# Self attention with its maxima turned one batch ahead, and its scores on two halves of the array

### What is the reference?

```python
def _attn(q, k, v):
    scale = 1.0 / math.sqrt(HEAD_DIM)
    scores = jnp.einsum('bqhd,bkhd->bhqk', q, k) * scale
    w = jax.nn.softmax(scores, axis=-1)
    out = jnp.einsum('bhqk,bkhd->bqhd', w, v)
    B, Lq = (out.shape[0], out.shape[1])
    return out.reshape(B, Lq, D_MODEL)

xn = _adaln(x, noise_emb, ln1_w, ln1_b)
q, k, v = jnp.split(xn @ qkv_w.T, 3, axis=-1)
sa = _attn(_rope(q), _rope(k), v) @ sa_out_w.T      # heads split as above
x = x + sa
```

### What does the change do?

`self_turn`, the turn of the maxima, becomes a step of its own and runs one batch ahead: batch n's turn stands between the scores and the row product of batch n - 1. The order on TensorE for batch n is now scores of n, turn of n + 1, row product of n, value sums of n - 1, maxima of n + 2; before it was turn of n, maxima of n + 1, scores of n, value sums of n - 1, row product of n. ScalarE copies the row of n + 1 ahead of the exponential of n. On VectorE the maxima of n + 2 are reduced after the spread of n + 2 and the copy of the sums of n - 1. The scores of a half of the columns use only the 64 dimensions in which that half is not zero, and the two halves alternate. In cross attention the copy of the values waits for the tiles that it overwrites, no longer for all tiles of two batches before.

```diff
-            def self_batch(n, first=False, more=True):
+            def self_turn(n):
+                pe.wait_ge(sa_max, n.count(1, 1))
+                if n.base % NB:
+                    pe.wait_ge(sa_row, n.count(2))
                 for half in range(2):
-                    if half == 0:
-                        pe.wait_ge(sa_max, n.count(1, 1))
                     for u in range(4 * half, min(U, 4 * half + 4)):
                         last = mm(ps[96:97, 6 + half, (u % 4) * P:(u % 4 + 1) * P], nmax[:, u:u + 1], ident16[:], start=True, stop=True)
                     last.then_inc(sa_t, 1)
...
+            def self_scores(n):
+                e = n.parity
+                at = n.tokens()
+                keys = slice(at.start, at.start + P)
+                high, low = [q[e][:, :, :].rearrange("p h q -> p (h q)") for q in (qsh, qsl)]
+                for k, (left, right) in enumerate(((khs, high), (khs, low), (kls, high))):
+                    if k == 1:
+                        pe.wait_ge(sa_qsl, n.count(1, 1))
+                    for half in range(2):
+                        dims = slice(half * P // 2, (half + 1) * P // 2)
+                        last = mm(ps[:, 2 * e + half, 0:2 * GQ], left[dims, keys], right[dims, half * 2 * GQ:(half + 1) * 2 * GQ], start=k == 0, stop=False)
+                last.then_inc(sa_s, 1)
+
+            def self_batch(n):
+                at = n.base % NB
+                self_scores(n)
+                if at < NB - 1:
+                    self_turn(n.plus(1))
+                self_shift(n)
+                if at:
+                    self_sum(n.plus(-1))
+                if at < NB - 2:
+                    self_max(n.plus(2))
...
                 self_max(n)
-                self_batch(n, first=True)
...
+                self_turn(n)
+                self_max(n.plus(1))
+                for i in range(NB):
+                    self_batch(n.plus(i))
...
 # ScalarE
+                self_row(n)
+                for i in range(NB):
+                    if i < NB - 1:
+                        self_row(n.plus(i + 1))
+                    self_exp(n.plus(i))
...
 # ScalarE, values in cross attention
                 if n.base >= 2:
-                    act.wait_ge(av_sum, n.count(KT, -KT))
+                    act.wait_ge(av_sum, n.plus(-2).count(KT, 4 * p + 4))
...
 # VectorE
             def self_max(n):
                 dve.wait_ge(sa_m, n.count(1, 1))
+                if n.base % NB:
+                    dve.wait_ge(sa_t, n.count(2))
...
+            def self_batch(n):
+                at = n.base % NB
+                if at < NB - 2:
                     dve.wait_ge(sa_s, n.count(1, 2))
                     spread_self(n.plus(2))
-                if not first:
+                if at:
                     copy_sums(n.plus(-1))
+                if at < NB - 2:
+                    self_max(n.plus(2))
```

More of the change, by code:

```diff
@@ L589, in self_sum @@
                 e = n.parity
+                pe.wait_ge(sa_exp, n.count(1, 1))
+                pe.wait_ge(sa_vpair, n.count(1, 1))
+                pe.wait_ge(sa_o, n.count(1, 1))
                 for t in range(4):
@@ L596, in self_sum @@
                 last.then_inc(sa_av, 1)
-            def self_batch(n, first=False, more=True):
-                e = n.parity
+            def self_turn(n):
+                pe.wait_ge(sa_max, n.count(1, 1))
+                if n.base % NB:
+                    pe.wait_ge(sa_row, n.count(2))
                 for half in range(2):
-                    if half == 0:
-                        pe.wait_ge(sa_max, n.count(1, 1))
                     for u in range(4 * half, min(U, 4 * half + 4)):
@@ L606, in self_batch, with self_shift @@
                     last.then_inc(sa_t, 1)
[L607 to L625, removed]
-                if not first:
-                    self_sum(n.plus(-1))
+            def self_shift(n):
+                e = n.parity
                 pe.wait_ge(sa_row, n.count(2, 2))
@@ L641, in self_attention @@
                 self_max(n)
-                self_batch(n, first=True)
[L643 to L646, removed]
+                self_turn(n)
+                self_max(n.plus(1))
+                for i in range(NB):
+                    self_batch(n.plus(i))
                 last = n.plus(NB - 1)
-                pe.wait_ge(sa_exp, last.count(1, 1))
-                pe.wait_ge(sa_vpair, last.count(1, 1))
-                pe.wait_ge(sa_o, last.count(1, 1))
                 self_sum(last)
@@ L1004, in project_self, with self_row @@
                     A(heads[:, :, :, 0:DH], ps[0:NQ, 5 + half, :].rearrange("p (t h c) -> p t h c", t=4, c=DH), ACT.Copy).then_inc(sa_v_ready, 1)
-            def self_batch(n):
-                e = n.parity
-                row = qdst[e][96:97, :, :, :].rearrange("p j h q -> p (j h q)")
+            def self_row(n):
+                row = qdst[n.parity][96:97, :, :, :].rearrange("p j h q -> p (j h q)")
                 for half in range(2):
@@ L1013, in self_batch, with self_exp @@
                     A(row[:, cols], ps[96:97, 6 + half, 0:cols.stop - cols.start], ACT.Copy).then_inc(sa_row, 1)
+            def self_exp(n):
+                e = n.parity
                 act.wait_ge(sa_shift, n.count(1, 1))
@@ L1017, in self_attention @@
             def self_attention(layer):
-                a = layer - 1
+                n = Batch(NB * (layer - 1))
                 project_self(layer)
[L1020 to L1024, removed]
+                self_row(n)
[3 more added lines that the diff above has]
+                    self_exp(n.plus(i))
                 first_keys(layer, 1)
@@ L1307, in copy_sums @@
                 nc.vector.tensor_copy(osums[:, :, n.tokens()], ps[:, 4, 0:NBLK * NQ].rearrange("p (c q) -> p c q", q=NQ)).then_inc(sa_o, 1)
-            def self_batch(n, first=False, more=True):
-                self_max(n.plus(1))
-                if more:
+            def self_batch(n):
+                at = n.base % NB
+                if at < NB - 2:
                     dve.wait_ge(sa_s, n.count(1, 2))
                     spread_self(n.plus(2))
-                if not first:
+                if at:
                     copy_sums(n.plus(-1))
+                if at < NB - 2:
+                    self_max(n.plus(2))
             def self_attention(layer):
@@ L1322, in self_attention @@
                 spread_self(n)
-                dve.wait_ge(sa_s, n.count(1, 1))
                 spread_self(n.plus(1))
                 self_max(n)
[L1326 to L1332, removed]
+                self_max(n.plus(1))
+                for i in range(NB):
+                    self_batch(n.plus(i))
                 copy_sums(n.plus(NB - 1))
```

### What did one profiled run look like?

The page is one execution under the profiler, slowest core; times in us unless marked ns, Lnnn a source line. Parts: engine busy times, 40 slices in busy tenths (PEclk is TensorE's granted clock), DMA queues, the critical chain, the costliest instruction groups (busy, mean ns, idle before and its releaser), DMA issues.

```text
span 1013.9 us, 22915 instructions
## 1 busy us (share of the span) xinstructions
PE 866.4 (85%) x9792; PEld 531.0 (52%) x9792; DVE 615.1 (61%) x1155; ACT 480.3 (47%) x682; POOL 466.4 (46%) x352
## 2 busy tenths in 40 slices
PE   3866778798699999998797999999889879999996
PEld 1444553443166666665442666666544336666663
DVE  5767637644966676752647666665343476666652
ACT  1243433241155555564442666666454226666653
POOL 4624224553727777740335265554124045556500
PEclk9877778979789999999997999999898779999999
DMA  5555433110202221151202033225110102322210
GB/s 166 223 149 167 137 150 129 23 24 1 76 2 78 77 78 48 47 188 42 47 1 76 9 103 97 73 47 178 59 46 1 45 31 49 107 78 48 70 26 10
DMA packets 33165, 76.14 MB, mean 75 GB/s; under 512 B 5576, under 2 KB 17960, under 8 KB 32424
## 3 DMA queue, kind: packets, MB, share of 16 engines
q1 hardware_dynamic: 31912, 68.53, 24.0%
q0 software_dynamic: 1152, 6.14, 1.6%
HBM read 40.64 MB, written 6.37 MB: 46 GB/s over the span
## 4 chain that ended last, share of the span: by engine, by line
PE 60%; DVE 27%; ACT 6%; DMA 4%; issue 3%; POOL 0%; DVEq 0%; ACTq 0%; SPq 0%; POOLq 0%
DVE partmax L1364 14%; PE ps L762 9%; PE ps L751 7%; PE ps L433 6%; PE ps L719 5%; PE ps L435 4%; PE ps L434 4%; DMA val<-in_ctxN 4%; PE ps L766 3%; PE ps L556 2%; PE ps L779 2%; PE ps L864 1%; ACT val L1046 1%; PE ps L726 1%; PE ps L591 1%
## 5 line engine op out<-in xcount | busy, mean ns | idle before, releaser
L1364 DVE TENSOR_REDUCE partmax<-ps 128x1 f32<-128x500 f32 x504 | 307.6, 671 | 90.5 <-PE ps L719 89.1
L1062 ACT ACTIVATE probT<-ps 125x896 f32<-125x896 f32 x288 | 249.0, 915 | 165.8 <-PE ps L751 165.6
L719 PE MATMUL ps<-kh,qsh 64*128 64x500 f16 (+1 forms) x504 | 145.2, 405 | 22.8 <-DVE partmax L1364 13.8
L751 PE MATMUL ps<-qdst,kst 97*125 97x224 f16 x1152 | 138.9, 264 | 3.8 <-issue 3.5
L751 PEld LDWEIGHTS ps<-qdst,kst 97*125 97x125 f16 x1152 | 122.3, 139 | 24.4 <-issue 10.6
L762 PE MATMUL ps<-probT,val 125*32 125x168 f32 x2304 | 128.8, 312 | 0.4
L719 PEld LDWEIGHTS ps<-kh,qsh 64*128 64x128 f16 (+1 forms) x504 | 35.7, 94 | 100.0 <-DVE partmax L1364 51.8
L766 PE MATMUL ps<-probT,val 125*32 125x56 f32 x2304 | 85.4, 213 | 0.0
L1615 POOL TENSOR_TENSOR qsl<-mask,ql 128x896 f16<-128x896 f16 x24 | 45.4, 1892 | 81.6 <-ACT probT L1004 81.6
L766 PEld LDWEIGHTS ps<-probT,val 125*32 125x32 f32 x2304 | 78.2, 110 | 6.8
L1587 POOL CAST kh<-krot 128x500 f16<-128x500 f32 x36 | 21.6, 599 | 117.5 <-ACT krot L1038 117.5
(11 more groups left out here) (274 smaller groups left out, 1520.0 us busy)
## 6 DMA issues: line engine op xcount, KB each, us to landing
ctx<-in_ctxT SPq DMA_DIRECT2D x24, 750.0 KB, 6.0
kst<-kh SPq DMA_DIRECT2D x192, 93.8 KB, 2.2
kst<-kl SPq DMA_DIRECT2D x96, 93.8 KB, 2.2
val<-in_ctxN SPq DMA_DIRECT2D x8, 750.0 KB
normed_context<-ropek POOLq DMA_DIRECT2D x8, 750.0 KB, 4.5
ctx<-normed_context SPq DMA_DIRECT2D x8, 750.0 KB, 4.3
wb<-in_w SPq DMA_DIRECT2D x1, 2053.5 KB, 15.5
wa<-in_w SPq DMA_DIRECT2D x1, 1932.0 KB, 11.1
```

The lines of the kernel that those rows point to most:

```text
L719: mm(ps[:, ring(r), 0:NC], rows, kh[n.parity][dims, chunk * NC:(chunk + 1) * NC], start=True, stop=True).then_inc(m_sum, 1)
L751: last = mm(ps[0:KP, 2 * (kt % 2) + j // 2, (j % 2) * GQ:(j % 2 + 1) * GQ], kst[e][:, j, kt * KP:(kt + 1) * KP], qdst[e][:, j, :, :].rearr ...
L1062: A(probT[:, kt % PTS, :].rearrange("p (s c) -> p s c", s=2), ps[0:KP, 2 * (kt % 2):2 * (kt % 2) + 2, 0:2 * GQ], ACT.Exp, scale=SCALE).the ...
L1364: nc.vector.tensor_reduce(partmax[:, u * CH + chunk:u * CH + chunk + 1], ps[:, 8 - RING + r % RING, 0:NC], AX.X, ALU.max).then_inc(m_read, 1)
```

### What were the times without the change?

| what | us |
|---|---|
| median of 3 runs (1009.68 to 1016.71) | 1014.38 |
| the profiled execution's own time | 1015.69 |
| its span in the profile | 1013.9 |
| TensorE busy | 866.4 (85%) |
| VectorE busy | 615.1 (61%) |
| ScalarE busy | 480.3 (47%) |
| GpSimd busy | 466.4 (46%) |
| window 204 to 236 us (self attention of layer 1): TensorE busy, granted clock | 30.06, 0.77 |
| window 497 to 526 us (layer 2): TensorE busy, granted clock | 25.44, 0.96 |
| window 757 to 789 us (layer 3): TensorE busy, granted clock | 28.44, 0.85 |

### Faster or slower?

Change in run time: +2.4%.

The changed kernel is slower. Its median is 1039.06 us over four runs (1032.99 to 1044.17), against 1015.55 us over four runs of the kernel before; the ratio is 1.0241, with a 95% interval of 1.0196 to 1.0286. The forecast was 1004 us. The ratio is taken over fast executions alone, without one of the kernel before at 1026.13 us, so it is not the quotient of the two medians.

What follows compares the result with a forecast made beforehand. TensorE was taken to bound self attention; after the change, GpSimd's product and VectorE's copy and spread at full clock, TensorE at the lower. Savings of about 5, 2.9 and 4 us, kept as 10, gave 1004 us, range 998 to 1010.

Steps and rivals of the forecast that it cites:

- The pairs halve the scores: Self attention on TensorE: two 64-row products run at once, so a batch's scores fall from 1.13 to about 0.57 us.
- Layer 2 stays at full clock, and layers 1 and 3 spend only part of the stage at the lower one: Self attention: layer 2 saves about 2.9 us at full clock; layers 1 and 3, partly at the lower clock, about 5 and 4.
- A batch at the lower clock saves 1.1 us: Self attention, layers 1 and 3: a lower-clock batch takes 5.27 us, TensorE stays the limit, each batch saves 1.1 us.
- A batch at full clock takes about 2.64 us, bounded by GpSimd and VectorE: Self attention: copy 0.28, GpSimd's product 1.88 and VectorE's spread 0.48 exclude each other, about 2.64 us instead of 2.90.
- The gain of 10 us: Whole kernel: layers 1, 2 and 3 save about 5, 2.9 and 4 us, sum 11 to 12, kept as 10.
- The strongest way to the other side: Self attention: GpSimd's back-to-back products starve VectorE's spread, adding 0.6 us to some 18 batches: 1025 us; slower overall given 0.05.
- The relaxed wait in cross attention brings nothing: Cross attention: TensorE is freed by 0.7 us a batch, but the next value product waits for VectorE's maxima: 0 gain.

### Why was the prediction wrong?

The main cause of the measured loss is TensorE's clock. The change runs the scores of self attention as pairs of 64-row products, and with them the clock, once it has fallen near the start of a stage, does not return to 2.4 GHz while batch follows on batch. (In layer 1 it came back once, for 3.4 us around a wait, and fell again.) The granted clock over the three self attentions went from 0.82, 1.00 and 0.90 to 0.61, 0.64 and 0.64, and their time from 111.3 to 132.2 us in the profiled executions. With only the pairs put into the kernel before, the time was 1038.9 us; with the new order and the relaxed wait but scores of 128 rows, it was 1011.1 us, against 1015.65 us before. Point by point:

- **The pairs halve the scores.** This was right. The prediction took it from pairs in cross attention; in the changed kernel three pairs follow each other every 0.20 us at full clock and every 0.35 to 0.37 us at the lower one; the six single products before followed each other at the same distances, and so took twice as long.
- **Layer 2 stays at full clock, and layers 1 and 3 spend only part of the stage at the lower one.** This is the step that failed. It carried the clock of the kernel before over to a stream of work that the kernel before did not have. In that kernel the clock fell behind waits of over 2.5 us in layers 1 and 3, and came back after about 14 and 7 us; in the batches of layer 2 it did not fall, behind a wait of the same 2.6 us. In the changed kernel it fell in all three layers, the wait in layers 2 and 3 being 2.9 us, and 25 us of work without a gap did not bring it back. A batch then takes 4.27 us instead of 2.90; over seven batches that would be 9.6 us, and layer 2 grew by 9.2.
- **A batch at the lower clock saves 1.1 us.** This was nearly right: 5.27 us less 1.1 would be 4.17, and 4.27 was measured. But it is a saving against a slow batch. Layer 2, with no slow batch before, went from 33.07 to 42.27 us.
- **A batch at full clock takes about 2.64 us, bounded by GpSimd and VectorE.** The size was right and the bound only in part, and the changed kernel hardly ever came there. With GpSimd made to wait for VectorE's spread (the writing of a batch's queries into their columns), the wait of TensorE near the start of layer 2 shrank from 2.95 to 0.84 us, layers 2 and 3 stayed at full clock with the pairs, and batches took 2.50, 2.85, 2.54, 2.82 and 2.54 us, 2.65 on average. The chain of waits gives 2.54 us to TensorE alone; every second batch waits 0.25 us more for VectorE's spread, while GpSimd was idle for 0.39 us or more in each batch.
- **The gain of 10 us.** With that one wait added the kernel took 1006.1 us, a ratio of 0.9889 (0.9851 to 0.9926), close to the forecast, but in part by luck. Layers 2 and 3 gained 4.7 and 7.8 us, where 2.9 and 4 were forecast, and layer 1, forecast to gain 5, lost 3.4, its clock staying down. Of the 4.7 us in layer 2, 1.7 are the shorter wait (0.84 us for 2.56), and 3.0 remain, about what was forecast.
- **The strongest way to the other side** was named as a VectorE starved by GpSimd in every batch, 1025 us. That was not it: in the changed kernel's slow batches the spread took 1.0 us instead of 0.6, and the chain of waits stayed on TensorE alone. Starvation mattered once in a stage, at the start, where in layers 2 and 3 it made the wait behind which the clock fell.
- **The relaxed wait in cross attention brings nothing.** This was right: two following batches of layer 2 lie 21.29 us apart before and 21.30 after. ScalarE's idle time for the value sums is gone from its row, but the next products wait for VectorE's maxima as before.

The page "TensorE: Matmul & The Clock Gate" of the Trainium skill says, in "What's actually happening", that "the default state is throttled, and activity releases the throttle". This case agrees where the scores are six products of 128 rows: there the clock returned to 1.00 within the stage. It differs where one would take the busy time of the profile for activity: the changed kernel shows TensorE busy for 25.00 of 25.00 us at 0.50, and so do the kernel that ran its 64-row products one by one, on the same rows of the array (30.00 of 30.00), and the one that left out three of the six products of 128 rows (25.00 of 25.00). The measurement decides: busy time did not tell whether the clock would return.

The page "SBUF — State Buffer" of the Trainium skill says, under "Terms", that VectorE and GpSimd share a pair of ports as an exclusive lock, and that the loser fully blocks. The trace agrees: VectorE's spread, 0.62 us by itself, took 3.90 us at the start of the stage in the changed kernel and ended 0.5 us after GpSimd's last product. It was held not by one GpSimd instruction but by three that followed each other.

What stays open is when the clock falls, and what it is in the six full-height products that brings it back. That the wait near the start of layers 2 and 3 mattered is shown, as the clock stayed up there when the wait shrank, though the wait added to GpSimd acts in the later batches too. Its length alone does not decide: the clock did not fall behind 2.57 us in layer 2 with scores of 128 rows and the new order, fell behind 2.57 us in layer 3 of the same execution and at 2.46 us with 64-row scores one by one, and with only the pairs in the kernel before it fell once with no wait over 0.88 us in the 7 us ahead. No run varied either by itself.

### What carries over to other kernels?

A change that spares TensorE work in a stretch that holds a wait can lose more by the clock than it saves: price the stretch at the lower level of 1.2 GHz too, and look at the granted clock before the busy time, which here was 25.00 of 25.00 us at 0.50. Look for the wait ahead of the fall: one added wait of GpSimd, which kept its queue from running ahead of VectorE, turned the same change from 1039 us into 1006 us. A clock read from the kernel before belongs to the instructions of the kernel before.

### What did the hardware show that was not expected?

- The clock kept its full level under the pairs for 17 us on end where it had not fallen (1.00 in layers 2 and 3 with the shorter wait), and kept its lower level under the same pairs for 25 us where it had (0.50 in layer 1 of the same execution). The same work ran at either level.
- The clock can fall behind short waits too: in the kernel before it was at 0.50 for some 3 us at the end of each self attention, behind a wait of 1.00 us; with the new order and scores of 128 rows, where that wait was 0.60 us, it did not fall there.
- Two 64-row products on different rows of the array pair up even if they don't stand side by side in the program. With the three of one half ahead of the three of the other in the program, the pairs started 0.35 us apart and a batch took 4.28 us, as with the halves in alternation; when both halves were put on the same rows, two products took 0.72 us.
